# Graph lists stored 32 columns at a time, histogram work placed between sort levels, flags made per node tile

## The edit

Three edits and one load order. (1) In the list stage SyncE stores a whole 32-column run with one transfer instead of one per 4-column chunk. A run may reach past its block's last chunk, so each store waits until the store before it has landed, and one semaphore `s_stored` takes the place of four; GpSimd's gather waits on it too. (2) Of the 40 sign batches of the first direction, 20 stay ahead of the first sort's level 10, two follow each of the levels 10 to 16, and six come after the sort's last turn. (3) The node-tile flags are laid out tile by tile and made by 25 comparisons of 800 two-byte words with a constant, instead of two broadcast comparisons of 10000 four-byte elements; TensorE's 25-column weight load then reads with a stride of 800 elements. (4) The node types are loaded before the edge attributes and the features.

```diff
--- before.py
+++ after.py
@@ -46,6 +46,7 @@
 EC = 400
 SC = 512
 SG = 10
+EARLY = 20
 SLOTS = 392
 RUN = 32
 RUNS = 4
@@ -210,7 +211,7 @@
         s1 = Arena()
         ids_i = s1.take(2, EC, dt=I32)
         tmp_i = s1.take(2, EC, dt=I32)
-        hif = s1.take(2, EC)
+        hib = s1.take(2, EC, dt=BF16)
         nlo = s1.take(2, EC)
         attr_sb = s1.take(EC, 5)
         raw = s1.take(EC, PAY)
@@ -242,7 +243,7 @@
         chunks_i = s1.take(TILES, dt=I32)
         chunks = s1.take(TILES)
         startf = s1.take(BLOCKS + 1)
-        hi_hot = accflat[:, 0:EC * TILES].bitcast(BF16).rearrange("p (l e b) -> p l e b", l=2, b=TILES)
+        hi_hot = accflat[:, 0:EC * TILES].bitcast(BF16).rearrange("p (b l e) -> p b l e", l=2, b=TILES)
         h_at = [0]
 
         def over_counts(a, b):
@@ -368,7 +369,7 @@
             s_full s_scat s_nodes s_rin s_fold s_qs s_aggd s_aggw s_od s_con s_attr s_x s_wt s_w s_out
             s_dve s_ln s_sq s_zero s_deg s_mdeg s_start s_issue s_pat s_hot s_prep s_steps s_hist s_hps s_place
             s_key s_turn s_even s_aside s_moved s_edge s_sorted s_csr s_spand
-            s_spanl s_masked s_rg0 s_rg1 s_rg2 s_rg3 s_rs0 s_rs1 s_rs2 s_rs3
+            s_spanl s_masked s_rg0 s_rg1 s_rg2 s_rg3 s_stored
             s_fill s_kvz s_log s_payw s_idx s_gap s_ang s_emb s_ex s_pe s_pvd s_dv3 s_pa0 s_pa1 s_g0 s_g1 s_g2
             s_g3 s_pvc s_ptp s_ptc s_pang s_rnd s_pen s_e0 s_pool3 s_init s_dvs s_xn
             s_last s_w40 s_w41 s_w4m s_gb s_typ4 s_oht4 s_bn s_xraw s_gbp s_z4 s_x5 s_tp5 s_t5 s_w5 s_gps s_lg
@@ -378,7 +379,7 @@
         passes = [{n: sem(f"s_{n}_{name}") for n in ("idx_in", "idx_out", "in0", "in1", "turned", "rows", "onehot",
                                                      "product", "out", "put0", "put1")} for name in ("kvq", "out", "moe")]
         s_pa = [S[f"s_pa{i}"] for i in range(2)]
-        s_rg, s_rs = ([S[f"{n}{i}"] for i in range(RUNS)] for n in ("s_rg", "s_rs"))
+        s_rg = [S[f"s_rg{i}"] for i in range(RUNS)]
         s_g = [S[f"s_g{i}"] for i in range(4)]
         s_we, s_w4 = [S["s_we0"], S["s_we1"]], [S["s_w40"], S["s_w41"]]
 
@@ -444,9 +445,9 @@
         def _(sp):
             sp.dma_start(con[:, :], cst).then_inc(S["s_con"], 16)
             sp.dma_start(ids_i, ids).then_inc(S["s_con"], 16)
+            sp.dma_start(type_i[:, :], types_col).then_inc(S["s_con"], 16)
             sp.dma_start(attr_sb, attr).then_inc(S["s_attr"], 16)
             sp.dma_start(xn[:, :, :], x.rearrange("(t p) n -> p t n", p=P)).then_inc(S["s_x"], 16)
-            sp.dma_start(type_i[:, :], types_col).then_inc(S["s_con"], 16)
 
             sp.wait_ge(S["s_nodes"], 1)
             sp.dma_start(order.rearrange("(p j) o -> p (j o)", p=P), node_of[:, :]).then_inc(S["s_full"], 16)
@@ -460,7 +461,7 @@
                 sp.dma_start(csr[l][SLOTS * P:, :].rearrange("(o p) w -> o (p w)", o=1),
                              zero[0:1, 0:RUN * PAY]).then_inc(S["s_kvz"], 16)
             for i in range(RUNS):
-                sp.sem_inc(s_rs[i], 16)
+                sp.sem_inc(S["s_stored"], 16)
             sp.wait_ge(S["s_prep"], 5)
             sp.wait_ge(S["s_log"], 6)
             sp.dma_start(raw_rows.rearrange("(p e) w -> p (e w)", p=P), raw.rearrange("p e w -> p (e w)"))\
@@ -478,34 +479,22 @@
             sp.wait_ge(S["s_spand"], 16 * BLOCKS)
             sp.dma_start(spans_i, span_rows.rearrange("(b p) w -> p b w", p=P)).then_inc(S["s_spanl"], 16)
             sp.wait_ge(S["s_start"], 2)
-            runs, at_chunk = sp.alloc_register("runs"), sp.alloc_register("at_chunk")
+            runs = sp.alloc_register("runs")
             sp.reg_mov(runs, 0)
-            stored = [sp.alloc_register(f"stored{i}") for i in range(RUNS)]
-            for i in range(RUNS):
-                sp.reg_mov(stored[i], 0)
             for b in range(BLOCKS):
                 lo, hi = chunk_range(sp, b)
-                count = chunk_count(sp, b)
-                done = sp.snap(runs, min_val=0, max_val=GMAX)
-                chunks_in = sp.snap(stored[b % RUNS], min_val=0, max_val=GMAX)
-                sp.reg_mov(at_chunk, 0)
-                with sp.Fori(lo, hi, 1) as g:
-                    k = sp.snap(at_chunk, min_val=0, max_val=GMAX)
-                    sp.wait_ge(S["s_masked"], done + k // (RUN // C) + 1)
-                    sp.dma_start(ell[:, bass.ds(sp.snap(g * (C * PAY)), C * PAY)],
-                                 run_buf[b % RUNS].rearrange("p c w -> p (c w)")
-                                 [:, bass.ds(sp.snap((k % (RUN // C)) * (C * PAY), min_val=0, max_val=(RUN - C) * PAY),
-                                             C * PAY)])\
-                        .then_inc(s_rs[b % RUNS], 16)
-                    sp.reg_mov(at_chunk, k + 1)
-                sp.reg_mov(runs, done + (count + RUN // C - 1) // (RUN // C))
-                sp.reg_mov(stored[b % RUNS], chunks_in + count)
+                with sp.Fori(lo, hi, RUN // C) as g:
+                    done = sp.snap(runs, min_val=0, max_val=GMAX)
+                    sp.wait_ge(S["s_masked"], done + 1)
+                    sp.wait_ge(S["s_stored"], 16 * done + 16 * RUNS)
+                    sp.dma_start(ell[:, bass.ds(sp.snap(g * (C * PAY)), RUN * PAY)],
+                                 run_buf[b % RUNS].rearrange("p c w -> p (c w)")).then_inc(S["s_stored"], 16)
+                    sp.reg_mov(runs, done + 1)
             filled = chunk_total(sp)
+            sp.wait_ge(S["s_stored"], 16 * sp.snap(runs, min_val=0, max_val=GMAX) + 16 * RUNS)
             for i in range(3):
                 sp.dma_start(ell[:, bass.ds(sp.snap((filled + 16 * i) * (C * PAY)), 16 * C * PAY)], zero[:, :])\
                     .then_inc(S["s_fill"], 16)
-            for i in range(RUNS):
-                sp.wait_ge(s_rs[i], 16 * sp.snap(stored[i], min_val=0, max_val=GMAX) + 16)
             sp.wait_ge(S["s_fill"], 48)
             sp.wait_ge(S["s_csr"], 16 * 9)
 
@@ -671,19 +660,21 @@
             pool.wait_ge(S["s_csr"], 16 * 9)
             pool.wait_ge(S["s_kvz"], 16 * 7)
             issue()
-            read = [pool.alloc_register(f"read{i}") for i in range(RUNS)]
-            for i in range(RUNS):
-                pool.reg_mov(read[i], 0)
+            runs, free = pool.alloc_register("runs"), pool.alloc_register("free")
+            pool.reg_mov(runs, 0)
             for b in range(BLOCKS):
                 count = chunk_count(pool, b)
-                chunks_in = pool.snap(read[b % RUNS], min_val=0, max_val=GMAX)
+
+                pool.reg_mov(free, 16)
                 with pool.Fori(0, (count + RUN // C - 1) // (RUN // C), 1) as k:
-                    pool.wait_ge(s_rs[b % RUNS], 16 * (chunks_in + k * (RUN // C)) + 16)
+                    done = pool.snap(runs, min_val=0, max_val=GMAX)
+                    pool.wait_ge(S["s_stored"], 16 * done + pool.snap(free, min_val=16, max_val=16 * RUNS))
                     issue()
                     pool.indirect_dma_start(
                         out=run_buf[b % RUNS].rearrange("p c w -> p (c w)"), out_offset=None, in_=csr[b // TILES],
                         in_offset=bass.IndirectOffsetOnAxis(ap=spans_i[:, b, 0:1], axis=0)).then_inc(s_rg[b % RUNS], 16)
-                pool.reg_mov(read[b % RUNS], chunks_in + count)
+                    pool.reg_mov(runs, done + 1)
+                    pool.reg_mov(free, 16 * RUNS)
 
             def by_type(sems, table_in, table_out, width, pairs, source_in, source_out, last_out, given=0):
 
@@ -809,13 +800,20 @@
                 for c in range(SG):
                     last = step(b, c, 0, slice(b * SG + c, b * SG + c + 1))
                 last.then_inc(S["s_steps"], 1)
-            with act.Fori(1, EC // (2 * SG), 1) as i:
+            with act.Fori(1, EARLY // 2, 1) as i:
                 for b in range(2):
                     act.wait_ge(S["s_hist"], 2 * i + b - 1)
                     for c in range(SG):
                         last = step(b, c, 0, bass.ds((2 * i + b) * SG + c, 1))
                     last.then_inc(S["s_steps"], 1)
 
+            def steps0(n):
+
+                act.wait_ge(S["s_hist"], n - 1)
+                for c in range(SG):
+                    last = step(n % 2, c, 0, slice(n * SG + c, n * SG + c + 1))
+                last.then_inc(S["s_steps"], 1)
+
             def evened(to, n):
 
                 act.wait_ge(S["s_turn"], n)
@@ -824,8 +822,12 @@
             for level in range(10, LEVELS + 1):
                 evened(keys[0][1 - key_buffer(level, "flipped")], 2 * level - 19)
                 evened(keys[0][1 - key_buffer(level, "turned")], 2 * level - 18)
+                for n in range(2):
+                    steps0(EARLY + 2 * (level - 10) + n)
 
             HIST0 = EC // SG
+            for n in range(EARLY + 14, HIST0):
+                steps0(n)
             stage = 0
 
             def carried_even(to, n):
@@ -1040,20 +1042,21 @@
 
                 pe.wait_ge(S["s_steps"], n + 1)
```

(25 more changed lines are left out.)

## The computation

```python
row, col = src, dst                     # 50000 edges
K, Q, V = typed_linear(x, W, b, node_type)   # 19 types
att, v = edge_msgs(K[row], Q[col], V[row], e1, e2)
att_i, v_i = edge_msgs(K[col], Q[row], V[col], e2, e1)
att = seg_softmax(att, col, n); att_i = seg_softmax(att_i, row, n)
res = concat(v * att, e0); res_i = concat(v_i * att_i, e0)
agg = segment_sum(res, col, n) + segment_sum(res_i, row, n)
x = x + (layernorm(typed_linear(concat(agg, agg), Wa, ba) + layernorm(x)) * gamma + beta)
x = x + moe(layernorm(x))               # 16 experts, top 2
```

## The kernel as it stood

| what | us |
|---|---|
| profiled execution, own time | 4444.63 |
| its span | 4442.8 |
| busy: VectorE, GpSimd, TensorE, ScalarE | 2314.2, 1940.0, 1935.9, 1381.1 |
| first sort of the keys ends (edge numbers read out) | 277.71 |
| second sort ends (last predicated copy begins) | 907.14 |
| list stage, first gather in the chain to the zero fill | 1028.56 to 1400.13 |
| TensorE's granted clock, 0 to 444, 555 to 888, 1111 to 1444, 1444 to 1555 us | 1.00, 0.52, 0.50, 0.67 |

### One profiled run, no edit

How to read it: one execution, slowest core, us unless ns; L and a number is a source line. 1 busy time by engine, 2 the same in 40 slices (tenths; PEclk the granted TensorE clock), 3 DMA queues, 4 the chain that set the end, 5 groups by cost and what they waited for, 6 DMA issues and landing times.

```text
span 4442.8 us, 47456 instructions
## 1 busy us (share of the span) xinstructions
PE 1935.9 (44%) x6067; PEld 1189.6 (27%) x6068; DVE 2314.2 (52%) x4440; ACT 1381.1 (31%) x3717; POOL 1940.0 (44%) x2144
## 2 busy tenths in 40 slices
PE   2311222220000671466666666665652274618881
PEld 1200111110000220233333443443431131316661
DVE  7289888850102000577777778787774103520005
ACT  5624444400000110355555455555551010002220
POOL 6037777132110345355555555555553542044440
PEclk9999755555555665566767666666675555559995
DMA  1003313391114111355554555455456312011222
GB/s 54 0 1 5 4 3 5 3 10 16 18 17 129 53 36 42 79 135 137 137 135 135 128 134 141 134 134 134 133 134 211 100 32 71 23 32 61 96 91 91
DMA packets 306008, 336.96 MB, mean 76 GB/s; under 512 B 192747, under 2 KB 250561, under 8 KB 303257
## 3 DMA queue, kind: packets, MB, share of 16 engines
q0 software_dynamic: 94240, 247.73, 21.4%
q1 hardware_dynamic: 211706, 88.64, 12.8%
HBM read 298.82 MB, written 48.88 MB: 78 GB/s over the span
## 4 chain that ended last, share of the span: by engine, by line
PE 18%; DVE 17%; issue 15%; DVEq 7%; DMA 7%; SPq 7%; POOL 4%; ACT 1%; POOLq 1%; ACTq 0%
PE bank L1186 7%; DVE arena L1692 3%; DVE arena L1695 3%; DMA rows_g<-rows_in,idx_in 3%; SPq L495 2%; PE bank L1139 2%; DVE arena L1714 2%; PE bank L1271 1%; PE bank L1177 1%; PE bank L1262 1%; POOL acc L773 1%; PE bank L1137 1%; DMA rows_g<-agg_rows,idx_in 1%; SPq L492 1%; POOL qs_rows L742 1%
## 5 line engine op out<-in xcount | busy, mean ns | idle before, releaser
L751 POOL DMA_INDIRECT arena<-kv,arena x896 | 873.0, 974 | 731.3 <-DVE arena L1714 443.6
L1186 PE MATMUL bank<-arena,con 128*128 128x260 f32 x1776 | 728.0, 580 | 559.3 <-DVE arena L1714 544.6
L1186 PEld LDWEIGHTS bank<-arena,con 128*128 128x128 f32 x1776 | 488.0, 288 | 798.9 <-issue 469.6
L655 POOL DMA_INDIRECT arena<-raw_rows,arena x392 | 398.7, 1017 | 306.6 <-issue 306.6
L1127 PE MATMUL bank<-con,rows_g 128*128 128x128 f32 x156 | 48.5, 409 | 713.8 <-DMA rows_g<-rows_in,idx_in 538.1
L1043 PE MATMUL bank<-arena,acc 128*25 128x129 bf16 x800 | 125.3, 293 | 506.3 <-ACT arena L805 467.3
L1692 DVE TENSOR_TENSOR arena<-arena 128x896 f32<-128x896 f32 x222 | 248.6, 1120 | 76.1 <-DVE arena L1687 74.1
L1177 PE MATMUL bank<-arena 40*128 40x384 f32 x476 | 260.2, 680 | 15.1 <-DVE arena L1663 14.7
L805 ACT ACTIVATE arena<-arena 128x129 bf16<-128x129 f32 x800 | 249.3, 392 | 43.1 <-DVE arena L1334 25.3
L1695 DVE TENSOR_REDUCE arena<-arena 128x16 f32<-128x896 f32 x222 | 241.4, 1088 | 27.1
L925 ACT ACT_TABLE_LOAD x111 | 142.4, 1283 | 340.9 <-PE bank L1177 340.4
(11 more groups left out here) (317 smaller groups left out, 4116.7 us busy)
## 6 DMA issues: line engine op xcount, KB each, us to landing
arena<-in_ew_dram SPq DMA_DIRECT2D x16, 1026.0 KB, 5.0
arena<-kv,arena POOLq DMA_INDIRECT x896, 3.3
arena<-in_Wa_dram SPq DMA_DIRECT2D x4, 2432.0 KB, 22.2
acc_rows<-acc SPq DMA_DIRECT2D x1, 6500.0 KB, 22.9
arena<-picked SPq DMA_DIRECT2D x2, 3200.0 KB, 16.9
arena<-raw_rows,arena POOLq DMA_INDIRECT x392, 2.3
arena<-in_Wk_dram SPq DMA_DIRECT2D x2, 1824.0 KB
arena<-in_Wv_dram SPq DMA_DIRECT2D x2, 1824.0 KB
```

The lines of the kernel that those rows point to most:

```text
L655: pool.indirect_dma_start(out=sorted_rows[0][:, n, :], out_offset=None, in_=raw_rows, in_offset=bass.IndirectOffsetOnAxis(ap=edge_i[:, col ...
L751: pool.indirect_dma_start(out=rows[:, j * C + c, :], out_offset=None, in_=kv, in_offset=bass.IndirectOffsetOnAxis(ap=idx[j][:, c:c + 1], a ...
L1186: last = pe.matmul(bank[b][:, 0:PVW], ident, pv[b][:, c, :], start=(c == 0), stop=(c == C - 1))
```

## Expected

The prediction took three waits, not TensorE's throughput, to bound the kernel where the change acts. Its sum was 4455 - 70 (first sort) - 200 (lists) = 4185 us; it stated 4182 us, range 4125 to 4235.

## Measured

Change in run time: -7.5%.

The changed kernel takes 4119.7 us (median of 4 runs, 4110.49 to 4120.16) against 4451.81 us of the kernel before on the same chip: a ratio of 0.9248, interval 0.9228 to 0.9268. The profiled execution has a span of 4118.2 us. The forecast was faster, 4182 us with a range of 4125 to 4235: the direction held, the gain is 332 us where 270 was predicted, and the time lies 5 us under the range.

The account below looks back on a forecast made before the run.

Parts of the forecast that it names:

- Removing the chunk stores saves time on the path: List stage: 222 stores of 10 KB in 372 us set the pace, GpSimd waiting 303.5 us; the saving is all on the path.
- A run takes 3.0 to 3.8 us, 150 to 190 us in all, so about 200 us are saved: List stage: fifty serial 80 KB stores, each landing, issuing and loop registers, take 150 to 190 us, saving about 200 us.
- A large store lands like a small one: List stage: an 80 KB store was priced as landing 1.6 us after issue.
- The start of the first sort gives about 70 us: First sort: earlier types, cheaper comparisons and moved sign batches save 84 us, less 11 and a few: about 70 us.
- A shorter rest may lower TensorE's clock later: After the lists: 200 us less rest before the projections may lower TensorE's granted clock, between half and two thirds, a little.
- The strongest way to the other side: Lists and message stage: 7 us serial stores save nothing, half clock costs over 70 us: about 4475 us; slower had chance 0.02.

## Looking back

### Why the prediction was right in direction and short in size

The main cause of the measured outcome is the number of times that SyncE goes through the loop of the list store. The list stage, from GpSimd's first gather to the zeros stored behind the lists, lasted 373.9 us with 222 stores of 10 KB and lasts 114.9 us with 50 stores of 80 KB. With that edit alone the kernel took 4191.7 us, 260 us under the 4452 us of before. With everything but that edit it took 4385.0 us, 67 us under it. When the 222 stores were kept and only about 0.24 us of register work around each was taken away, the stage fell to 320.4 us. Of the 259 us, 208 are the 172 turns of 1.2 us that are gone, and 51 are a lighter step from one block to the next, 2.23 us instead of 3.27, with one read of a block number less.

**Removing the chunk stores saves time on the path: right.** The waits named the stores as what GpSimd was held by (303.5 us), and that wait fell to 55.0 us.

**A run takes 3.0 to 3.8 us, 150 to 190 us in all, so about 200 us are saved: wrong, and this is the step that failed.** The prediction put three terms one after the other: 1.6 us until a store has landed, 1.4 us to issue it, and up to 1 us of loop registers. The distance measured from store to store is 2.23 us. The 1.4 us was no price of issuing: the issuing instruction is 0.34 us in both kernels, and the distance of two stores in the kernel before was 1.20 us inside a block and 1.67 us over the whole stage, with all of SyncE's register work and reads in it. In the new loop the register work for the next block runs while the store is still on its way, so the two are not added; the longer one counts, 2.08 us of SyncE's instructions or the landing, 1.9 us on average, with 0.16 us from there to the next issue. When one read of a block's bounds was taken off SyncE in the changed kernel, 0.56 us of work less brought 0.11 us per store, and the waits for the store before grew from 5.5 us to 29.4 us: the two are that near. The term came out at 259 us instead of 200; with 259 the sum of the prediction would have been 4455 - 70 - 259 = 4126 us, inside the range by 1 us.

The Trainium skill, page "Perfetto Trace Analysis", section "DMA Instruction — HWDGE (DVE, Sync)", says that the start shown for such an instruction is the moment at which its semaphores are satisfied, and that the movement of the data is not in its window. The traces agree: the store's instruction shows 0.34 us at 10 KB and at 80 KB, though it lands after 1.6 and 1.7 us. The wait for the previous store stands here on the register instruction ahead of it, and shows only as a gap before that instruction, which itself stays at 37 to 42 ns.

**A large store lands like a small one: right.** It was priced at the 1.6 us of the small stores, and the large ones land in 1.7 at the median, 1.87 on average. Waiting for the store before cost the changed kernel 5.5 us of its list stage; no run leaves that wait out. The Trainium skill, page "DMA: Bandwidth & Descriptors", section "Anatomy of one DMA — SWDGE (gpsimd) path", puts a fixed cost of about 2.0 us on a transfer that GpSimd issues, most of it the confirmation that the last byte is written. These stores are issued by SyncE: the measured medians of 1.6 and 1.7 us are below that figure, and like it they hardly depend on the size, a tenth of a microsecond for eight times the bytes.

**The start of the first sort gives about 70 us: right, 67 us.** VectorE came to level 10 of the sort 20.8 us sooner (23 forecast), the flags took 8.24 us (8 forecast), level 10 began 79 us sooner (84 forecast), the batches of signs between levels were free (100.2 us from there to the end of the sort, as before), and the batches after the last turn cost 11.63 us (11 forecast). The cause is the placement above all: with all 40 batches put back ahead of level 10, and flags and load order kept, VectorE stood 67.9 us there again and the kernel took 4161.8 us, 42 us more.

**A shorter rest may lower TensorE's clock later: it cost nothing.** The granted clock of the message stage was 0.68 of full in the profile before and 0.61 after, and from the end of the list stage to the end of the kernel they took 3043.8 us and 3044.8 us. That the shorter rest lowered the clock is not shown: seven runs of the kernel before had a mean clock of 0.609 to 0.665 over the whole kernel, and their times did not follow it (4447.1 us at 0.612, 4451.0 us at 0.665). The strongest way to the other side, serial stores of 7 us each and a message stage held back by its clock, did not come: a store came every 2.23 us.

### What to carry to other kernels

When a queue engine issues many small transfers from a loop, price the loop by that engine's own instruction lines, with register arithmetic, reads of bounds and branches. Neither the landing time nor the mean distance of two transfers tells it. Before adding a wait for landing to the issuing work, ask which of them run at the same time: here it was the larger that counted. Where transfers wait for each other, reckon with the mean landing and not with the median: 1.94 against 1.8 us in the run where that wait set the pace. Independent work that stands ahead in an engine's queue can stall another engine's stage, as the 40 batches did here for 68 us; spread over the gaps of the stage, two to a level, it cost nothing.

### What the runs showed of the hardware

- Reading one bound from SBUF into a register takes SyncE 0.27 us, and 0.56 us with the check of its range and the gaps; a store's own instruction takes 0.34 us. The Trainium skill, page "DMA: Bandwidth & Descriptors", section "Latency and other measured facts", gives about 600 ns as the floor of such a load; the instruction is shorter here, and the sum with its register work is near it.
- The granted TensorE clock of a stretch differs between runs of the same code. In the profile of the kernel before it was 1.00, the level of 2.4 GHz, for the first 444 us. The kernel with the list edit alone, whose instructions up to there are the same, was at half, 1.2 GHz, from 222 to 444 us. The first 111 us of that, before and with the list edit alone:

```profile
222.00:333.00 111.00, 13.33 (x61) 7.52 (x61) 95.57 (x173) 23.22 (x50) 41.43 (x41) 1.00 0.03 1
...
222.00:333.00 111.00, 13.32 (x61) 7.52 (x61) 95.57 (x172) 23.21 (x50) 41.82 (x41) 0.50 0.03 1
```

  The columns are the stretch, its length, busy us and instructions of TensorE's matmuls, its weight loads, VectorE, ScalarE and GpSimd, the granted clock, the share of the DMA engines, and GB/s. VectorE is busy 95.57 us of that stretch at either clock, and the second sort ends at the same place (its last predicated copy begins at 907.1 and at 906.5 us): the clock cost this part nothing.
- The message stage did not follow TensorE's clock either. The same view of 1500 us, of the kernel before:

```profile
1900.00:3400.00 1500.00, 944.19 (x2257) 591.47 (x2256) 1174.64 (x2391) 762.50 (x1973) 830.46 (x853) 0.68 0.50 133
```

  and of the kernel after, moved up by 325.5 us:

```profile
1574.50:3074.50 1500.00, 1018.73 (x2259) 624.71 (x2259) 1176.21 (x2395) 761.28 (x1979) 833.49 (x853) 0.61 0.50 134
```

  TensorE is 75 us busier with the same work, and the number of instructions done in the stretch is the same within 6. Over seven profiles, the time from the end of the list stage to the end of the kernel is 3038.3 to 3051.9 us, and it does not go by the clock: a mean of 0.67 over the whole kernel went with 3043.8 us, 0.61 with 3041.4 and with 3051.9 us, and 0.60 with 3044.8 us.
- Small VectorE operations ran long beside GpSimd's tensor products (128 x 512, 1.4 us each, the sign tables of the sort). The same 25-element conversion of the node places, before and after, where it now falls at the same time as they:

```profile
37.20 0.18 DVE L1326 CAST acc<-place_i 128x25 f32<-128x25 int32 x1
...
25.80 1.12 DVE L1333 CAST acc<-place_i 128x25 f32<-128x25 int32 x1
```

  Of the 13 us that the earlier types gave, 9.5 were left when the last of them was done. In the kernel before, where the products run from 20.8 to 30.9 us, a conversion of 19 elements at 26.36 us took 1.12 us as well; but not every small operation beside them is long (0.18 us at 25.59 us after). That the two engines get in each other's way is argued from the overlap alone; no run took it apart.
